# Entry of a mixture-of-experts stage: first two experts' token rows by counting, router shares in a tensor of their own, places and tile list on GpSimd

**Profile.** How to read it: one execution, slowest core, us unless ns; L and a number is a source line. 1 busy time by engine, 2 the same in 40 slices (tenths; PEclk the granted TensorE clock), 3 DMA queues, 4 the chain that set the end, 5 groups by cost and what they waited for, 6 DMA issues and landing times. The chain is left out here.

```text
span 786.3 us, 11209 instructions
## 1 busy us (share of the span) xinstructions
PE 720.5 (92%) x3293; PEld 566.9 (72%) x3293; DVE 631.5 (80%) x1273; ACT 446.9 (57%) x626; POOL 260.3 (33%) x263
## 2 busy tenths in 40 slices
PE   3599999999999999999788579999999999999994
PEld 2467777777777777777456557888888888888883
DVE  5769858889699766666679789889999899999890
ACT  2322225554355565656543446788888888887771
POOL 2000017761477577777772000111111211111101
PEclk9599999999999999999989697999999999999998
DMA  6524448885688788898862579978979999999932
GB/s 181 188 67 140 134 153 272 271 268 172 205 294 270 244 252 291 291 293 272 276 197 88 176 275 406 374 286 297 349 284 366 375 375 369 373 388 376 378 126 27
DMA packets 52077, 204.77 MB, mean 260 GB/s; under 512 B 9422, under 2 KB 9422, under 8 KB 37444
## 3 DMA queue, kind: packets, MB, share of 16 engines
q1 hardware_dynamic: 33108, 145.69, 50.3%
q0 software_dynamic: 18928, 58.60, 25.8%
HBM read 176.46 MB, written 27.80 MB: 260 GB/s over the span
## 5 line engine op out<-in xcount | busy, mean ns | idle before, releaser
L544 POOL DMA_INDIRECT rows_sb<-h_dram,row_of x190 | 211.9, 1115 | 200.6 <-DMA h_dram<-h_sb 136.3
L671 ACT COPY h_sb<-p_h 125x512 f32<-125x512 f32 x80 | 47.0, 587 | 180.0 <-PE p_h L725 180.0
L613 DVE TENSOR_TENSOR rows_lo<-rows_sb,rows_hi 128x512 fp32r<-128x512 f32 x190 | 129.8, 683 | 14.3 <-ACT rows_hi L677 14.0
L723 PE MATMUL p_h<-wt_hi_sb,xt_hi 128*125 128x512 f32 x320 | 127.1, 397 | 0.6 <-DVE wt_lo_sb L565 0.6
L725 PE MATMUL p_h<-wt_hi_sb,xt_lo 128*125 128x512 f32 x320 | 127.1, 397 | 0.0
L724 PE MATMUL p_h<-wt_lo_sb,xt_hi 128*125 128x512 f32 x320 | 127.1, 397 | 0.0
L677 ACT CAST rows_hi<-rows_sb 128x512 fp32r<-128x512 f32 x190 | 106.4, 620 | 14.8 <-DMA rows_sb<-h_dram,row_of 14.1
L565 DVE TENSOR_TENSOR wt_lo_sb<-w_nat,wt_hi_sb 128x512 fp32r<-128x512 f32 x64 | 44.0, 691 | 68.6 <-ACT wt_hi_sb L665 68.2
L742 PE MATMUL p_sum<-rows_hi,seg_hot 128*125 128x512 f32 x190 | 81.6, 430 | 8.9 <-DVE rows_lo L613 7.7
L972 POOL DMA_INDIRECT tokens<-token_dram,rows_of_tokens x16 | 15.7, 983 | 209.7 <-ACT rows_of_tokens L1183 164.4
L1005 DVE TENSOR_TENSOR g_lo_sb<-stage_gate,g_hi_sb 128x2048 fp32r<-128x2048 f32 x34 | 76.4, 2285 | 1.6 <-ACT g_hi_sb L1170 0.9
(11 more groups left out here) (236 smaller groups left out, 1371.1 us busy)
## 6 DMA issues: line engine op xcount, KB each, us to landing
stage_up<-in_L_ffn_up_w SPq DMA_DIRECT2D x32, 1024.0 KB, 6.5
stage_gate<-in_L_ffn_gate_w SPq DMA_DIRECT2D x30, 1024.0 KB, 7.6
stage_down<-in_L_ffn_down_w SPq DMA_DIRECT2D x30, 1024.0 KB, 7.1
h_dram<-h_sb SPq DMA_DIRECT2D x80, 224.0 KB
w_nat<-in_L_gnn_W_rel SPq DMA_DIRECT2D x17, 1024.0 KB, 8.0
rows_sb<-h_dram,row_of POOLq DMA_INDIRECT x190, 4.8
h_dram<-h_sb SPq DMA_DIRECT2D x80, 26.0 KB
stage_gate<-in_L_ffn_down_w SPq DMA_DIRECT2D x2, 1024.0 KB, 8.1
```

What stands on the lines that cost most here:

```text
L544: nc.gpsimd.indirect_dma_start(rows_sb[:, b % ROWS], None, h_dram[0:1 + made(n) * TP], bass.IndirectOffsetOnAxis(ap=row_of[:, b:b + 1].bit ...
L613: v.tensor_tensor(rows_lo[:, b % PARTS], rows_sb[:, b % ROWS], rows_hi[:, b % PARTS].bitcast(F32), ALU.subtract).then_inc(part_lo, 1)
L671: s.copy(h_sb[:, i % OUTS], p_h[0:TP, i % 2]).then_inc(h_taken, 1)
L723: m.matmul(o, xt_hi[:, dc, at], wt_hi_sb[:, j % 2, dc], start=False, stop=False)
```

**Timings so far.**

| | us |
|---|---|
| three runs | 789.54, 792.53, 791.81 (median 791.81) |
| the profiled execution: time / span | 788.04 / 786.3 |
| mean granted TensorE clock in the span | 0.961 of full speed |

**Computes.**

```python
# N = 625 tokens, D = 512, E = 16 experts, F = 1024, TOP_K = 2, all float32
x = x + gnn(layernorm(x), src, dst, edge_type_8, ...)     # 10625 edges, 16 relation matrices of 512 x 512
x = x + moe(layernorm(x))

def moe(x):                                               # router_w: 16 x 512
    router_logits = x @ router_w.T
    top_vals, top_idx = jax.lax.top_k(router_logits, 2)
    weights = jax.nn.softmax(top_vals, axis=-1)
    combine = zeros((N, 16)).at[arange(N)[:, None], top_idx].set(weights)
    out = 0
    for wg, wu, wd, ce in zip(gate_w, up_w, down_w, combine.T):
        hid = silu(x @ wg) * (x @ wu)
        out = out + ce[:, None] * (hid @ wd)
    return out
```

**Modification.** The tokens of tile 0 and tile 1 (experts 0 and 1) are found ahead of the full choice: an expert is one of a token's two if fewer than two logits are above its own, which four VectorE instructions count (`above`, `n_above`, `early_mask`), and an early rank product on TensorE gives the places. Tile 0's tokens go into PSUM and on to ScalarE and VectorE in two halves. Tile 1's row numbers come from a one-hot product (`second_hot`), and its gather no longer waits for the shares, which now go to `share_dram` and are gathered by themselves, one more indirect DMA for each tile. The places (`slot_hot`, `tag`) and the tile list move from VectorE to GpSimd, except four instructions of the list; the product of the slots stands behind the turn of tile 1's tokens on TensorE, that of the first shares behind tile 1's gate product. The diff, without semaphores, constants and buffers, and without the lines that VectorE loses, which stand above from `rank_full` to `list_ready`:

```diff
-        token_dram = nc.dram_tensor("token_dram", [N + 1, D + NX], F32).ap()
+        token_dram = nc.dram_tensor("token_dram", [N + 1, D], F32).ap()
+        share_dram = nc.dram_tensor("share_dram", [N + 1, NX], F32).ap()
...
             sp.dma_start(out_rows[part], x2[part]).then_inc(x2_stored, 16)
         sp.wait_ge(list_ready, 1)
         n = sp.value_load(later_tiles[:], min_val=0, max_val=MAXOV) + NX
+        sp.wait_ge(shares_ready, 1)
+        sp.dma_start(share_dram[1:N + 1].rearrange("(t p) e -> p t e", p=TP), shares[:, 0]).then_inc(shares_stored, 16)
         def reload_or_keep(k, e):
...
+        def gather_shares(e):
+            q.indirect_dma_start(share_rows[:], None, share_dram, bass.IndirectOffsetOnAxis(ap=rows_of_tokens[:].bitcast(U32), axis=0)
+                                 ).then_inc(shares_loaded, 16)
+
         def add_rows(e):
...
             q.indirect_dma_start(out, bass.IndirectOffsetOnAxis(ap=rows_of_out[:].bitcast(U32), axis=0), y_sb[:], None,
                                  compute_op=ALU.add).then_inc(y_added, 16)
+        iota = expert_iota[:].unsqueeze(1).to_broadcast([TP, T, NX])
+
+        def wide(a):
+            return a.unsqueeze(2).to_broadcast([TP, T, NX])
+
+        pool.wait_ge(mask_ready, 1)
+        q.tensor_tensor(gap[:], best[:, 1], best[:, 0], ALU.subtract).then_inc(gap_ready, 1)
+        for c in range(2):
+            q.tensor_tensor(named[:, c], hot[:, c], wide(token_id[:]), ALU.mult)
+
+
         pool.wait_ge(ln2_stored, 32)
+        pool.wait_ge(token_rows_ready, 1)
+        pool.sem_inc(rows_seen, 1)
...
+                             ).then_inc(tokens_loaded, 16)
+        pool.wait_ge(rank_ready, 1)
+        n_tok, n_extra, cum = rank[:, T], extra[:], upto
+        q.memset(in_group[:, 0:FIXED], 1.0)
+        link("pool", pool, q.tensor_scalar(n_extra, n_tok, float(P), None, ALU.is_gt))
+        for k in range(2, T):
+            link("pool", pool, q.tensor_scalar(more[:], n_tok, float(k * P), None, ALU.is_gt))
+            link("pool", pool, q.tensor_tensor(n_extra, n_extra, more[:], ALU.add))
+        q.tensor_scalar(in_group[:, FIXED:NX], n_extra[:, FIXED:NX], 1.0, None, ALU.add)
+        link("pool", pool, q.tensor_copy(in_group[:, NX:GROUPS], n_extra[:, 0:FIXED]))
+        link("pool", pool, q.tensor_copy(cum[:, 0], in_group[:]))
+        shifts = (1, 2, 4, 8, 16)
+        for k, shift in enumerate(shifts):
+            a, b = cum[:, k % 2], cum[:, (k + 1) % 2]
+            q.tensor_copy(b[:, 0:shift], a[:, 0:shift])
+            link("pool", pool, q.tensor_tensor(b[:, shift:GROUPS], a[:, shift:GROUPS], a[:, 0:GROUPS - shift], ALU.add))
+        pool.sem_inc(groups_ready, 1)
+        end = cum[:, len(shifts) % 2]
+        group, begin, within, beyond = [list_f[:, k] for k in range(4)]
+        for c in range(2):
+            i = q.tensor_tensor(picked[:, c], hot[:, c], rank[:, 0:T], ALU.mult)
+        link("pool", pool, i)
+        for half in (8, 4, 2):
+            link("pool", pool, q.tensor_tensor(picked[:, :, :, 0:half], picked[:, :, :, 0:half], picked[:, :, :, half:2 * half], ALU.add))
+        link("pool", pool, q.tensor_tensor(place[:], picked[:, :, :, 0], picked[:, :, :, 1], ALU.add))
+        link("pool", pool, q.tensor_scalar(nth_tile[:], place[:], float(P), None, ALU.is_ge))
+        for k in range(2, T):
+            link("pool", pool, q.tensor_scalar(step[:], place[:], float(k * P), None, ALU.is_ge))
+            link("pool", pool, q.tensor_tensor(nth_tile[:], nth_tile[:], step[:], ALU.add))
+        link("pool", pool, q.tensor_scalar(step[:], nth_tile[:], -float(P), None, ALU.mult))
+        link("pool", pool, q.tensor_tensor(step[:], step[:], place[:], ALU.add))
+        nths, names = nth_tile[:].rearrange("p c t -> p (c t)"), named[:].rearrange("p c t e -> p (c t) e")
+        steps = step[:].rearrange("p c t -> p (c t)")
+        for c in range(2 * T):
+            q.tensor_scalar(slot_hot[:, c], slot_iota[:], steps[:, c:c + 1], None, ALU.is_equal)
+        for j in range(T):
+            link("pool", pool, q.tensor_scalar(in_nth[:, j], nths, float(j), None, ALU.is_equal))
+            i = q.tensor_tensor(tag[:, :, j], in_nth[:, j].unsqueeze(2).to_broadcast([TP, 2 * T, NX]), names, ALU.mult)
+        i.then_inc(places_ready, 1)
+        pool.wait_ge(list_counted, 1)
+        q.tensor_scalar(beyond, group, float(NX), None, ALU.is_ge)
+        link("pool", pool, q.tensor_tensor(within, tile_iota[:], begin, ALU.subtract))
+        q.tensor_scalar(tile_kept[:], within, 0.0, None, ALU.is_gt)
+        link("pool", pool, q.tensor_scalar(begin, beyond, -float(NX), None, ALU.mult))
+        link("pool", pool, q.tensor_tensor(group, group, begin, ALU.add))
+        link("pool", pool, q.tensor_tensor(within, within, beyond, ALU.add))
+        link("pool", pool, q.tensor_scalar(within, within, float(T - 1), None, ALU.min))
+        q.tensor_copy(tile_expert[:], group)
+        link("pool", pool, q.tensor_scalar(within, within, float(NX), None, ALU.mult))
+        link("pool", pool, q.tensor_tensor(begin, within, group, ALU.add))
+        q.tensor_copy(tile_column[:], begin)
+        q.tensor_scalar(later_tiles[:], end[0:1, GROUPS - 1:GROUPS], float(NX), None, ALU.subtract).then_inc(list_ready, 1)
+        pool.wait_ge(slots_ready, 1)
+        link("pool", pool, q.tensor_scalar(spare[:], slot_rows[:, 0], 0.0, spare_row[:, 0:1], ALU.is_equal, ALU.mult))
+        link("pool", pool, q.tensor_scalar(slot_rows[:, 1], slot_rows[:, 0], -1.0, None, ALU.add))
+        q.tensor_tensor(slot_rows[:, 1], slot_rows[:, 1], spare[:], ALU.add).then_inc(out_rows_ready, 1)
+        gather(2)
         pool.wait_ge(shares_stored, 16)
-        for e in range(1, 4):
-            gather(e)
+        q.indirect_dma_start(second_share_rows[:], None, share_dram, bass.IndirectOffsetOnAxis(ap=rows_of_second[:].bitcast(U32), axis=0)
+                             ).then_inc(second_share_loaded, 16)
+        gather_shares(2)
+        gather(3)
+        gather_shares(3)
+        pool.wait_ge(list_ready, 1)
         pool.wait_ge(x2_stored, 32)
-        pool.wait_ge(list_ready, 1)
         n = pool.value_load(later_tiles[:], min_val=0, max_val=MAXOV) + NX
         with pool.Fori(4, n) as e:
             add_rows(e - 4)
             gather(e)
...
+        def first_x_low(h):
+            dve.wait_ge(xt_hi_ready, h + 1)
+            v.tensor_tensor(xs_lo[:, 2 * h:2 * h + 2].rearrange("p c n -> p (c n)"), p_first[h],
+                            xs_hi[:, 2 * h:2 * h + 2].rearrange("p c n -> p (c n)").bitcast(F32), ALU.subtract).then_inc(xt_lo_ready, 1)
+
         def x_low(e):
...
                                 ALU.subtract).then_inc(ht_lo_ready, 1)
+        first_two = logits[:, :, 0:2].rearrange("p t e -> p e t")
+        link("dve", dve, v.tensor_tensor(above, logits[:].unsqueeze(1).to_broadcast([TP, 2, T, NX]),
+                                         first_two.unsqueeze(3).to_broadcast([TP, 2, T, NX]), ALU.is_gt))
+
+        link("dve", dve, v.tensor_tensor(above[:, 1, :, 0], logits[:, :, 0], logits[:, :, 1], ALU.is_ge))
+        link("dve", dve, v.tensor_reduce(n_above[:], above, AX.X, ALU.add))
+        v.tensor_scalar(early_mask[:], n_above[:], 2.0, None, ALU.is_lt).then_inc(early_mask_ready, 1)
+        dve.wait_ge(early_rank_full, 1)
+        dve.wait_ge(early_mask_ready, 1)
+        link("dve", dve, v.scalar_tensor_tensor(early_place[:], p_early, 1.0, early_mask[:], ALU.add, ALU.mult))
+        for t in range(T):
+            i = v.tensor_scalar(first_hot[:, t], slot_iota[:], 1.0, early_place[:, 0, t:t + 1], ALU.add, ALU.is_equal)
+        i.then_inc(first_hot_ready, 1)
+        for t in range(T):
+            i = v.tensor_scalar(second_hot[:, t], slot_iota[:], 1.0, early_place[:, 1, t:t + 1], ALU.add, ALU.is_equal)
+        i.then_inc(second_hot_ready, 1)
+        low("g", 0, 0)
+        first_x_low(0)
+        low("g", 0, 1)
...
             if c == 0:
+                first_x_low(1)
                 link("dve", dve, v.scalar_tensor_tensor(rest, hot[:, 0], -3.0e38, logits[:], ALU.mult, ALU.add))
         v.tensor_tensor(mask[:, 0:T], hot[:, 0], hot[:, 1], ALU.add).then_inc(mask_ready, 1)
-        v.tensor_tensor(gap[:], best[:, 1], best[:, 0], ALU.subtract).then_inc(gap_ready, 1)
-        for c in range(2):
-            v.tensor_tensor(named[:, c], hot[:, c], wide(token_id[:]), ALU.mult)
-
...
         low("u", 0, 0)
         low("u", 0, 1)
-
...
             low("u", e + 1, 0)
             low("u", e + 1, 1)
-        n = dve.value_load(later_tiles[:], min_val=0, max_val=MAXOV) + NX
-        next_inputs(1)
+        low("g", 1, 0)
+        low("g", 1, 1)
         hidden(0)
+        x_low(1)
+        dve.wait_ge(groups_ready, 1)
+        cum = upto
+        end = cum[:, len(range(5)) % 2]
+        ends = end[0:1].unsqueeze(1).to_broadcast([1, LISTED, GROUPS])
+        nth = tile_iota[:].unsqueeze(2).to_broadcast([1, LISTED, GROUPS])
```

(184 more changed lines are left out.)

9 lines of the change are left out of this document (4 added, 5 removed).

**Predicted.** TensorE never stops from about 480 us until the tail, so only the entry counts: when tile 1's and tile 2's gate products begin. Sum: -0.5 + 3.5 + 2 = +5 us; forecast 797 us, range 788 to 806.

**Outcome.** The kernel now needs 2.5% more time.

The changed kernel is slower: 810.84 us median of 10 runs, against 791.14 us for the kernel before, a ratio of 1.0254 (95% interval 1.023 to 1.0277). The forecast was 797 us, with a range up to 806.

A forecast was written before the change was run, and what follows sets the result against it.

The forecast's parts named there:

- the price of GpSimd's chain: Places on GpSimd: about 56 instructions, together about 18 us, ready near 475 us; 2 us added for the busy VectorE.
- The 18 us: GpSimd's places chain: some 39 small instructions at 0.19 us and a gap, 17 wide ones nearer 0.5 us.
- The 2 us: Added to the sum for GpSimd arithmetic beside a VectorE at nine tenths, which no row showed.
- The early entry: Stage entry: counting starts tile 0's one-hot products some 2.5 us sooner; halving their hand-over saves about 1 us more.
- tile 1's gather leave the path: Entry: tile 1's gather, 7.91 us from 464.36, moves up to about 457 us and leaves the path.
- The first shares: Their product follows tile 1's gate product, delaying ScalarE's down weight; tile 2's gate product 23.7 us behind, not 19.9: 3.5 lost.

**Why the prediction was wrong.**

**The main cause.** The changed kernel took 810.84 us beside 791.14 for the kernel before. TensorE, which has tile 1's tokens turned by 471 us, takes the product of the slots next and waits 21.5 us for the places, because GpSimd computes them between VectorE's low parts. GpSimd's chain takes 34.4 us, from 458.10 to 492.53 us. With the whole arithmetic put back on VectorE the kernel took 796.63 us in place of 810.84; with the places alone put back, 797.46 us. Of the 34.4 us, 12.3 were shown to be holding: with VectorE's low parts replaced by memsets, the chain took 22.1 us and the kernel 798.31 us.

**What holds GpSimd.** In the kernel after, one GpSimd instruction is stretched to the length of each VectorE low part, and as soon as VectorE is idle or reads from PSUM the same instructions are short (start us, us, engine, line, instruction):

```profile
465.37 0.22 POOL L1031 TENSOR_TENSOR extra<-extra,more 125x16 f32<-125x16 f32 x1
...
465.60 4.49 DVE L1107 TENSOR_TENSOR g_lo_sb<-stage_gate,g_hi_sb 128x2048 fp32r<-128x2048 f32 x2 [2.54 <-ACT g_hi_sb L1244]
465.68 2.31 POOL L1030 TENSOR_SCALAR more<-rank 125x16 f32<-125x16 f32 x1
```

The second of these GpSimd instructions does the work of its neighbours of 0.25 us and lasts 2.31, until the first of the two low parts has ended. Six instructions stretched by 1.9 to 2.1 us each make 11.6 of the 12.3 us; two more (`picked`), beside short VectorE instructions of the list, make 0.7. The Trainium skill, "SBUF — State Buffer", section "Who interferes with whom", says the same: a VectorE instruction with two SBUF inputs contends with a GpSimd instruction that reads SBUF, and the later one blocks until the first has finished, while one with at most one SBUF input, outside VectorE's two-port modes, does not contend. By that rule three observations fit: the low parts hold GpSimd, `hid` with an operand in PSUM and the memsets do not. A fourth is longer than it gives: with the places alone put back on VectorE, one GpSimd copy was held not for one instruction but for 7.85 us, through a run of them.

**The step of the prediction that failed** is the price of GpSimd's chain. It was put at 18 us for some 56 instructions, plus 2 us because VectorE is busy beside it, so that the places would be ready near 475 us and tile 1's gate product would start about where it did before. The 18 us were a little low: beside the memsets these instructions take 20.2 us (22.1 with the gap, `named` and the gather ahead of them), a small one being 0.2 to 0.3 us and 0.07 us to the next. The 2 us were wrong by a factor of six: the holding was 12.3. The only GpSimd arithmetic in the profile before lies in the first 7 us of the program, so the 2 us came from no row, and the idle price was carried over to a place where VectorE was busy 18.7 of 23.1 us (458.10 to 481.15), most of it in low parts of 2.28 us. What the runs showed in their place is about one instruction held for each of the six low parts that fall into the chain. Counted from the start of the stage (ScalarE's first cast of a gate weight), the forecast has the places ready at 33.8 us; they came at 48.8. Without the low parts they came at 36.6, so 12.2 of the 15.0 us are the holding.

**The early entry** came true, but paid almost nothing by itself. The prediction let counting bring tile 0's one-hot products 2.5 us forward; from the start of the stage they begin 3.3 us in and not 5.9, which is 2.6 us. It also let tile 1's gather leave the path. With all arithmetic on VectorE, TensorE did not wait for that gather, and the turn of tile 0's hidden values (the "turn" of a tile from here on) came 29.0 us behind the start of the stage, against 35.4 before. But in that kernel the tile list had moved too, behind tile 1's inputs. With the list back in its old place on VectorE, 6.4 us of work in front of tile 1's low gate parts, the turn came at 34.9 us, only 0.5 us sooner than before, and TensorE waited 6.0 us for the hidden values. So the lead needed both: without the list's move 5.9 of the 6.4 us were gone, because with the gather out of the path VectorE's string was next in line. The change as made had no use for either, as TensorE's turn of tile 0 came 14.1 us later than before, behind the slots product.

**The first shares.** The prediction said that setting their product behind tile 1's gate product holds back ScalarE's down parts and makes the step from tile 1's gate product to tile 2's 23.7 us long and not 19.9, 3.8 us more, of which its sum took 3.5. With all arithmetic on VectorE and the list in its old place, the step between the turns of tiles 0 and 1, which spans these two products, was 24.4 us against 20.8, with ScalarE waiting 10.9 us for the shares' product: 3.5 us longer. In the change itself the step is 22.9 us, 2.1 longer. The size agrees with the prediction in the first of these kernels, and is 1.4 us under it in the change.

**What the prediction did not name** is the tile list. The queue that loads weights waits for it before tile 2's weights; it comes 52.6 us behind the start of the stage and not 28.5, and the queue waited 31.9 us. In the chain of the kernel after, a down half-weight takes 16.94 us to land, where the median before was 7.1:

```profile
527.03 16.94 DMA stage_down<-in_L_ffn_down_w
```

In steps this is about 2 us of the 20. With the arithmetic on VectorE but the list behind tile 1's inputs (36.5 us), the steps behind tiles 2 and 3 were 21.2 and 19.9 us; with the list back in its old place (29.8 us), 18.1 us both. With the places alone put back and the list on GpSimd (40.3 us), the late list showed elsewhere: TensorE waited 5.8 us for tile 2's tokens, whose gather stands behind the list on GpSimd.

**The sum** of the profiled executions, from the start of the stage: 14.1 us more up to tile 0's turn, 2.1 in the step behind it, 1.9 in the next steps, where weights are late, about 0.6 from later steps of 18.10 us in place of 18.06, and 1.3 between the last turn and the end. These are the 20.0 us. The last two parts are in every kernel that keeps the share tensor and its gathers; what makes them wasn't tried.

**What stays open.** Even the best of these kernels, with everything back on VectorE and the list early, was 0.3% slower than the kernel before (795.68 us beside 791.68, ratio 1.0033, 1.0008 to 1.0057). That the product of the first shares causes most of that was argued, not tested by moving it: from ScalarE's wait of 10.9 us, and from TensorE, which in that step spends 1.0 us on the product and waits 1.5 us for the low hidden part behind it.

**What to carry to other kernels.**

Price work moved to an idle engine at what its instructions take beside the neighbour that stays busy: count the neighbour's long instructions with two SBUF operands that fall into the chain, and add the length of one for each, or of several where they follow each other without a gap. Then look at what stands first in line behind the chain: here it was a product on TensorE, which runs in order, and which only later tiles needed. A small table from which the DMA queue chooses its next loads is on the path of the weights as well. And before taking a wait out of the path, look at what ends next: here the gather's wait went, VectorE's string of work took its place, and half a microsecond was gained.

**What the hardware showed.**

- A GpSimd copy of two elements per partition took 7.85 us beside three low parts and the instructions ahead of them on VectorE; its neighbours 0.2 us.
- VectorE lost little to the holding: its low parts of gate weights took 2.285 us in the mean in the kernel before and in the kernel after, and no VectorE row beside GpSimd's chain is stretched by more than 0.04 us there. With memsets in place of low parts some short VectorE instructions with two SBUF operands ran longer beside GpSimd's: the one that sums the shares took 0.39 us in place of 0.24.
- GpSimd's indirect DMA was held too: GpSimd's instruction for the issue of tile 1's gather took 2.96 us beside a low part and 1.01 us beside a memset.
- Ten one-hot instructions of 128 elements took 5.82 us on GpSimd (L1058), in the kernel after, and 1.72 us on VectorE, in the kernel before.
